# Moving the feed-forward's first 512 tokens and two weight splits out of an attention phase's drain

### What does this kernel compute?

```python
x = layer_norm(hidden, ln1_w, ln1_b)
q, k, v = x @ q_w + q_b, ctx @ k_w + k_b, ctx @ v_w + v_b     # 16 heads of 32
attn = softmax(where(mask, q @ k.T / sqrt(32), min))
hidden = (attn @ v) @ cproj_w + cproj_b + hidden
y = layer_norm(hidden, ln2_w, ln2_b)                          # the feed-forward begins here
y = gelu(y @ fc_w + fc_b) @ proj_w + proj_b                   # 512 -> 2048 -> 512
return hidden + y
```

### Which lines change?

The load of block 0, its statistics and its normalising move from body 8 to body 7 (statistics ahead of step 1, normalising ahead of step 2, GpSimd's scale and shift behind it). TensorE turns one tile at the end of each step of body 8, all through PSUM bank 0, and ScalarE and VectorE split that tile at the end of the same step. GpSimd, in body 8, makes the low halves of weight units 0 and 1, four passes of 128x512 each; VectorE keeps the other six units. The buffers of three rows and three activations change places, and the row of the output bias is loaded after the last full body. Waits that name the low halves go by the engine that makes them.

```diff
@@ -346,6 +346,8 @@
                     wait(sp, sem["dve_xn"], vf * TT + TT)
                 sp.dma_start(xin[:], rows_of(x_in, vf + 1)).then_inc(sem["x_in"], 16)
                 sp.dma_start(cin[:], rows_of(ctx_in, vf + 1)).then_inc(sem["c_in"], 16)
+            if ph.then and v == NB - 1:
+                ph.then.sync_head(sp, 0)
             if GQA and F:
 
                 wait(sp, sem["dve_mask"], vf)
@@ -402,7 +404,7 @@
                     sp.wait_ge(sem["dve_T"], item_no(v, u, ("O", 1)) + 1)
                 sp.dma_start(rows_of(x_out, vo), xo[:]).then_inc(sem["out_st"], 16)
             if ph.then and v in (NB - 1, NB):
-                ph.then.sync_head(sp, v - (NB - 1))
+                ph.then.sync_head(sp, v - (NB - 1) + 1)
 
         bodies(sp, body)
         if not ph.then:
@@ -447,8 +449,8 @@
                         nc.gpsimd.tensor_tensor(xres[:, t], xres[:, t], rows["ob"][:], ALU.add).then_inc(sem["pool_res"], 1)
             if has_ln and nxt(v):
                 norm_rows(vf + 1)
-            if ph.then and v == NB:
-                ph.then.gpsimd_head(pool)
+            if ph.then and v in (NB - 1, NB):
+                ph.then.gpsimd_head(pool, v - (NB - 1))
             if outp(v) and post_ln:
                 pool.wait_ge(sem["dve_pmv"], vo * TT + TT)
                 nc.gpsimd.tensor_tensor(pveps[:], pmv[:, :, 1], eps[:], ALU.add).then_inc(sem["pool_pve"], 1)
@@ -626,6 +628,8 @@
 
                     dve.wait_ge(sem["pe_T"], ahead(v, u))
                     norm_apply(vf + 1)
+                if ph.then and v == NB - 1 and g in (1, 2):
+                    ph.then.vector_norm(dve, g - 1)
                 sa = back_step(vf, vb, g, 2)
                 sp_ = back_step(vf, vb, g, 3)
                 for p in range(NPAIR):
@@ -922,6 +926,8 @@
                     turn_outputs(v, u, vb, g)
                 if v == 0 and g < 2 and W_T:
                     turn_weights(2 + g)
+                if ph.then and v == NB:
+                    ph.then.tensor_head(pe, g)
                 if ph.then and v == NB + 1 and g < 2:
                     ph.then.tensor_fill(pe, g)
             if F:
@@ -932,13 +938,12 @@
             if F:
                 bank_free(v, u, ("V", 1))
                 token_product("V", 1, cT, wv, NK)
+            if ph.then and v == NB:
+                ph.then.tensor_head(pe, STEPS)
             if B:
                 turn_outputs(v, u, vb, 3)
             if N:
                 turn(v, u, "c", csrc, vf + 1)
-            if ph.then and v == NB:
-                ph.then.tensor_head(pe)
-
         def turn_outputs(v, u, vb, g):
 
             bank_free(v, u, ("BT", g))
@@ -952,6 +957,8 @@
     ph.sync, ph.gpsimd, ph.scalar, ph.vector, ph.tensor = sync, gpsimd, scalar, vector, tensor
 
     ph.sem = sem
+    ph.last_turned, ph.last_normed = count(NB - 1), NB * TT
+    ph.front_evicted = count(NB)
     ph.last_front = item_no(NB - 1, 0, ("V", 1)) + 1
     ph.evicted = count(NB + 2)
     ph.pairs, ph.units = NB * STEPS * NPAIR, NB * STEPS * UNITS
@@ -1008,21 +1015,36 @@
             body(u, True)
         body(NBLK - 1, False)
 
+    N_POOL = 2
+
+    def split_done(eng, j):
+
+        if j >= N_POOL:
+            eng.wait_ge(sem["w_lo"], j - N_POOL + 1)
+        elif j >= 0:
+            eng.wait_ge(sem["w_lop"], j + 1)
+
     def load_weights(sp, j):
 
-        wait(sp, sem["w_lo"], j - 1)
+        split_done(sp, j - 2)
         sp.dma_start(stage[j % 2], wunits[j][0]).then_inc(sem[f"w_in{j % 2}"], 16)
 
     def sync_head(sp, part):
 
         if part == 0:
-            sp.wait_ge(prev.sem["pe_T"], prev.last_front)
+            sp.wait_ge(prev.sem["pe_T"], prev.last_turned)
+            sp.wait_ge(prev.sem["dve_xn"], prev.last_normed)
+            sp.wait_ge(prev.sem["pool_b"], prev.last_normed)
             sp.wait_ge(prev.sem["out_st"], 32)
             sp.dma_start(xin[:], rows4(x_in, 0)).then_inc(sem["x_in"], 16)
+            for n, src in (("g", "L0_xattn_ln2_w"), ("b", "L0_xattn_ln2_b")):
+                sp.dma_start(rows[n][:], A[src].partition_broadcast(P)).then_inc(sem["row_in"], 16)
+        elif part == 1:
+            sp.wait_ge(prev.sem["pe_T"], prev.last_front)
             load_weights(sp, 0)
-            for n, src in (("g", "L0_xattn_ln2_w"), ("b", "L0_xattn_ln2_b"), ("ob", "L0_xattn_proj_b")):
-                sp.dma_start(rows[n][:], A[src].partition_broadcast(P)).then_inc(sem["row_in"], 16)
             load_weights(sp, 1)
+            sp.wait_ge(prev.sem["dve_T"], prev.front_evicted)
+            sp.dma_start(rows["ob"][:], A["L0_xattn_proj_b"].partition_broadcast(P)).then_inc(sem["ob_in"], 16)
         else:
             load_weights(sp, 2)
             load_weights(sp, 3)
@@ -1053,19 +1075,29 @@
         pool.wait_ge(sem["pool_ve"], n + 1)
         nc.gpsimd.tensor_tensor(rstd[:], veps[:], c["half"][:, 0:T4], ALU.pow).then_inc(sem["pool_rs"], 1)
         if isinstance(n, int) and n == 0:
-            pool.wait_ge(sem["row_in"], 48)
+            pool.wait_ge(sem["row_in"], 32)
         for t in range(T4):
             pool.wait_ge(sem["dve_xn"], n * T4 + (t + 1))
             nc.gpsimd.tensor_tensor(xin[:, t], xin[:, t], rows["g"][:], ALU.mult).then_inc(sem["pool_g"], 1)
             pool.wait_ge(sem["pool_g"], n * T4 + (t + 1))
             nc.gpsimd.tensor_tensor(xin[:, t], xin[:, t], rows["b"][:], ALU.add).then_inc(sem["pool_b"], 1)
 
-    def gpsimd_head(pool):
-        nc.gpsimd.memset(eps[:], 1e-5).then_inc(sem["eps_set"], 1)
-        pool.wait_ge(sem["eps_set"], 1)
-        norm_rows(pool, 0)
+    def gpsimd_head(pool, part):
+        if part == 0:
+            nc.gpsimd.memset(eps[:], 1e-5).then_inc(sem["eps_set"], 1)
+            pool.wait_ge(sem["eps_set"], 1)
+            norm_rows(pool, 0)
+        else:
+            for j in range(N_POOL):
+                pool.wait_ge(sem["w_hi"], j + 1)
+                dst = wunits[j][1]
+                for k in range(KC):
+                    last = nc.gpsimd.tensor_tensor(dst[LO][:, k], stage[j % 2][:, k], dst[HI][:, k], ALU.subtract)
+                last.then_inc(sem["w_lop"], 1)
 
     def gpsimd(pool):
+        pool.wait_ge(sem["ob_in"], 16)
+
         def body(u, N):
             pool.wait_ge(sem["xres_in"], u * 16 + 16)
             for t in range(T4):
@@ -1077,7 +1109,7 @@
 
     def bank_of(n, t):
 
-        return B_F + t if isinstance(n, int) and n == 0 else B_T
+        return 0 if isinstance(n, int) and n == 0 else B_T
 
     def high_weights(act, j):
         act.wait_ge(sem[f"w_in{j % 2}"], 16 * (j // 2 + 1))
@@ -1094,11 +1126,10 @@
 
     def scalar_head(act, g):
 
+        if g < STEPS:
+            high(act, 0, g)
         if g in (1, 2):
             high_weights(act, g - 1)
-        if g == STEPS:
-            for t in range(T4):
-                high(act, 0, t)
 
     def scalar(act):
         high_weights(act, 2)
@@ -1150,16 +1181,14 @@
 
     def vector_head(dve, g):
 
-        if g == 0:
+        if g < STEPS:
+            low(dve, 0, g)
+
+    def vector_norm(dve, part):
+        if part == 0:
             norm_stats(dve, 0)
-        if g == 1:
+        else:
             norm_apply(dve, 0)
-            low_weights(dve, 0)
-        if g == 2:
-            low_weights(dve, 1)
-        if g == STEPS:
-            for t in range(T4):
-                low(dve, 0, t)
 
     def vector(dve):
         low_weights(dve, 2)
@@ -1190,8 +1219,7 @@
 
     def turn(pe, n, t):
 
-        if not (isinstance(n, int) and n == 0):
-            pe.wait_ge(sem["dve_x"], n * T4 + t)
+        wait(pe, sem["dve_x"], n * T4 + t)
         pe.wait_ge(sem["pool_b"], n * T4 + (t + 1))
         for k in range(KC):
             last = nc.tensor.transpose(ps[:, bank_of(n, t), k * P:(k + 1) * P], xin[:, t, k * P:(k + 1) * P], ident[:])
@@ -1233,18 +1261,21 @@
 
     FILLS = 2
 
-    def tensor_head(pe):
-
-        pe.wait_ge(prev.sem["act_exp"], prev.units)
-        pe.wait_ge(prev.sem["act_pt"], prev.pairs)
-        pe.wait_ge(prev.sem["dve_pt"], prev.pairs)
-        for t in range(T4):
-            turn(pe, 0, t)
+    def tensor_head(pe, g):
+
+        if g == 0:
+            pe.wait_ge(prev.sem["dve_T"], prev.front_evicted)
+        if g < STEPS:
+            turn(pe, 0, g)
+        else:
+            pe.wait_ge(sem["dve_x"], T4)
 
     def tensor_fill(pe, j):
 
         if j == 0:
-            pe.wait_ge(sem["dve_x"], T4)
+            pe.wait_ge(prev.sem["act_exp"], prev.units)
+            pe.wait_ge(prev.sem["act_pt"], prev.pairs)
+            pe.wait_ge(prev.sem["dve_pt"], prev.pairs)
         up(pe, 0, j)
 
     def tensor(pe):
@@ -1550,8 +1582,8 @@
 L0_AT = {"wq": 0, "wk": 16384, "wv": 32768, "xin": 49152, "cin": 53248, "norm": 57344, "xT": 61440, "cT": 69632, "E": 77824,
          "row0": 86016, "row1": 88064, "row2": 90112, "st": 92160, "V": 124928, "Pb": 129024, "PTb": 137216, "wo": 153600,
          "yT": 169984, "OTs": 178176, "y": 180224, "xres": 184320, "xo": 188416, "row3": 192512}
```

(14 more changed lines are left out.)

### What did one profiled run look like?

How to read it: one execution, slowest core, us unless ns; L and a number is a source line. 1 busy time by engine, 2 the same in 40 slices (tenths; PEclk the granted TensorE clock), 3 DMA queues, 4 the chain that set the end, 5 groups by cost and what they waited for, 6 DMA issues and landing times. The chain is left out here.

```text
span 1912.2 us, 34859 instructions
## 1 busy us (share of the span) xinstructions
PE 1730.8 (91%) x11889; PEld 1408.3 (74%) x11889; DVE 1060.2 (55%) x2932; ACT 958.5 (50%) x2488; POOL 281.9 (15%) x248
## 2 busy tenths in 40 slices
PE   4999999989999999699957899999998499999997
PEld 3787777768888888479956777777775377788885
DVE  5666666564422221134435778888887366666654
ACT  3656555553222222123225777777775156656563
POOL 3111111031321210000010001111012411111100
PEclk9999999999999999799977999999999699999999
DMA  6645555543101010313335233443431455545542
GB/s 200 171 144 165 158 165 167 153 157 126 66 1 66 0 45 0 132 66 121 110 106 146 69 94 102 108 108 74 97 80 50 160 166 160 166 154 165 166 138 83
DMA packets 129183, 220.20 MB, mean 115 GB/s; under 512 B 12397, under 2 KB 47690, under 8 KB 129098
## 3 DMA queue, kind: packets, MB, share of 16 engines
q1 hardware_dynamic: 129098, 219.09, 38.1%
HBM read 153.96 MB, written 65.08 MB: 115 GB/s over the span
## 5 line engine op out<-in xcount | busy, mean ns | idle before, releaser
L531 ACT ACTIVATE l_Pb<-ps,l_negmax 128x256 f32<-128x256 f32 x512 | 235.6, 473 | 205.1 <-DVE l_negmax L659 205.1
L636 DVE COPY l_PTb<-ps 128x512 f32<-128x512 f32 x256 | 176.3, 689 | 269.3 <-PE ps L875 269.0
L875 PEld LDWEIGHTS ps<-ident,l_Pb 128*128 128x128 f32 x2048 | 223.1, 142 | 109.9 <-issue 96.4
L875 PE MATMUL ps<-ident,l_Pb 128*128 128x128 f32 x2048 | 283.7, 282 | 6.1 <-DVE l_PTb L636 4.8
L528 ACT ACTIVATE l_Pb<-l_Pb,l_negmax 128x256 f32<-128x256 f32 x512 | 218.5, 497 | 95.8 <-DVE l_negmax L654 95.3
L825 PE MATMUL ps<-l_xT,l_wq 128*128 128x256 f32 x1152 | 215.5, 308 | 19.5 <-DVE l_E L715 6.1
L825 PEld LDWEIGHTS ps<-l_xT,l_wq 128*128 128x128 f32 x1152 | 166.4, 198 | 32.8 <-DVE l_E L715 12.8
L654 DVE CUSTOM_DVE_ANT_0 l_Pb<-ps,l_maskN 128x256 f32<-128x256 f32 x512 | 187.1, 419 | 1.0 <-issue 0.9
L1227 PE MATMUL ps<-mlp_w,mlp_gT 128*128 128x512 f32 x768 | 185.8, 391 | 0.0
L1210 PE MATMUL ps<-mlp_xT,mlp_w 128*128 128x512 f32 x768 | 183.0, 389 | 1.3 <-DVE mlp_xT L1148 1.3
L516 ACT ACTIVATE l_PTb<-ps 128x512 f32<-128x512 f32 x256 | 151.5, 592 | 58.9 <-PE ps L875 56.8
(11 more groups left out here) (167 smaller groups left out, 2402.3 us busy)
## 6 DMA issues: line engine op xcount, KB each, us to landing
split<-l_E SPq DMA_DIRECT2D x64, 512.0 KB, 2.7
l_st<-split SPq DMA_DIRECT2D x128, 256.0 KB
l_cin<-in_ctx SPq DMA_DIRECT2D x32, 512.0 KB, 5.2
l_st<-split SPq DMA_DIRECT2D x128, 128.0 KB
hidden<-l_xo SPq DMA_DIRECT2D x24, 512.0 KB, 3.1
l_xin<-hidden SPq DMA_DIRECT2D x24, 512.0 KB, 4.3
l_xres<-hidden SPq DMA_DIRECT2D x24, 512.0 KB, 4.6
l_qst<-split SPq DMA_DIRECT2D x96, 128.0 KB
```

The lines of the kernel that those rows point to most:

```text
L531: last = nc.scalar.activation(Pb[:, t, h], ps[:, B_A + t, (h % 2) * S:(h % 2 + 1) * S], ACT.Exp, bias=negmax[:, t, h:h + 1], accum_out=sum ...
L636: nc.vector.tensor_copy(PTb[:, sp_[1] % 2, 1, 2 * p:2 * p + 2, :], ps[:, B_PT + 1, :].rearrange("p (h s) -> p h s", h=2)).then_inc(sem["dv ...
L875: last = nc.tensor.transpose(ps[:, B_PT + kt, hh * S + t * P:hh * S + (t + 1) * P], Pb[:, t, 2 * p + hh, kt * P:(kt + 1) * P], ident[:])
```

### What were the times without the change?

| What | Before |
|---|---|
| Time, median of 3 runs | 1916.13 us (1912.95 to 1917.52) |
| Profiled execution: time, span | 1913.98 us, 1912.2 us |
| Busy share of the span: TensorE, VectorE, ScalarE, GpSimd | 91%, 55%, 50%, 15% |
| TensorE busy in 360 to 370 us (body 7) | 10.00 of 10 us, granted clock 1.00 |
| TensorE busy in 370 to 380, 380 to 390, 390 to 400, 400 to 410 us | 7.28, 8.44, 7.64, 6.56 us, clock 1.00, 0.83, 1.00, 0.83 |
| TensorE busy in 410 to 420, 420 to 430 us | 7.78, 10.00 us, clock 1.00 |
| Six output matmuls of the drain (L793) at 392.14 and at 403.58 us | 1.54 us, 2.65 us |
| VectorE statistics of block 0 (L1128), at 385.72 us | 2.47 us |

### What was expected?

The prediction took TensorE to be bound by slower chains feeding it in the drain: about 9 us gained, less perhaps 1, 1.5 and 1 us, leaves about 5.5 us, so 1911.0 us, range 1907.0 to 1915.0.

### Faster or slower?

The kernel needs nearly the same time, 0.4% less.

The changed kernel took 1908.39 us (median of 13 runs, 1905.4 to 1912.98) against 1916.75 us for the kernel before (median of 13, 1909.9 to 1921.47). The ratio is 0.996, with a 95% interval of 0.9948 to 0.9972: 0.004 of 1916.75 us is 7.7 us less, between 5.4 and 10.0 us.

A forecast was written before the change was run, and what follows sets the result against it.

The forecast's parts named there:

- The 4.79 us wait for the copy: Last drain step but one: TensorE's 4.79 us stand for VectorE's late copy of the transposed probabilities should go.
- the 1 us that was estimated: Drain: six matmuls run after the stall at a lower clock, 2.65 us against 1.54 us, give back about 1 us.
- The turns' 1.93 us: Tail of the drain: the sixteen turns, 1.93 us, leave it for steps with idle time.
- ScalarE's and VectorE's tile copies: Inside the steps: these copies cost perhaps 1 us of the gain.
- the last tile's copies: Before the last head outputs: TensorE waits 1.5 us for these copies, a cost.
- the first product's 1.30 us wait: First feed-forward product: its 1.30 us wait for the last turned tile's low half should go.
- Four tiles' normalising: Batch before: normalising four tiles instead of two, 3.83 us, uses up the slack and costs about 1 us.
- GpSimd's low halves come in time: Drain: eight passes of 1.3 us from about 397, first quarter's half ready at about 403, before the first product.
- The feared case: GpSimd passes of 3.20 us delay the first product, normalising stalls the batch before: about 1920 us; slower by over 0.2%: 0.07.
- About 5.5 us in all: Whole kernel: about 5.5 us of gain remain after the costs and reach the end through a solid row of matmuls.

### Why was the prediction right in direction and total, and wrong in one step?

The main cause of the measured outcome is that block 0's statistics and normalising left VectorE's queue in the drain. Before, the copy that feeds TensorE's transposes stood behind 3.83 us of normalising and 3.35 us of a low half, and TensorE waited 4.79 us. With the load, statistics and normalising moved alone, turns and low halves left as they were, the wait fell to 1.81 us and the kernel took 1912.32 us, ratio 0.9965 (0.9951 to 0.9978); the whole change has 0.996 (0.9948 to 0.9972). GpSimd's scale and shift moved along, and the low half ahead of the copy then took 2.29 us instead of 3.35 us. From the last product of the last full body to the output product behind the first up product it took 35.16 us with the normalising moved alone, 35.60 us with the whole change, and 41.00 us before. Of these 5.84 us 2.98 us are that wait; 1.0 us is the six matmuls behind it, which took 1.63 us instead of 2.65 us at a lower clock, and 0.93 us a wait for the division of the last head outputs, which is gone too.

The other two parts nearly cancel. With GpSimd's low halves added and the tiles still turned at the end, that stretch fell from 35.16 to 32.56 us, and the kernel took 1905.91 us, ratio 0.9928 (0.9914 to 0.9942). Turning one tile per step through bank 0, which is the only difference from there to the changed kernel, put it back to 35.60 us, 3.04 us longer. About 0.6 us of that is a first up product at a lower clock (3.47 us against 2.86 us). These lengths are of one profiled execution each and scatter by up to 1.5 us; the timed ratio of 0.9928, too, lies apart from 0.9965 and 0.996, which lie together. No run turned the tiles in the steps through another bank, or with ScalarE's high half elsewhere, so how the 3.04 us divide is read from the traces and not shown by an experiment.

Point by point:

- *The 4.79 us wait for the copy goes.* Right: the eight transposes run in one row. The six matmuls that had followed the stall at a low clock took 1.64 us after 2.65 us, the 1 us that was estimated.
- *The turns' 1.93 us leave the tail and lie in steps with idle time; hiding them is a gain.* Wrong, and the step that failed. The steps had no idle time where the turns were put: from the turn of a step's head outputs to the next head outputs TensorE took 0.75 us with a tile turned between and 0.31 us without, and up to the last head outputs the drain is 1.31 us longer than with the turns at the end (25.27 against 23.96 us). The fourth tile held up the turn of the last head outputs by 2.37 us more (4.04 against 1.67 us). The tail behind gave back only 1.25 us (2.82 against 4.07 us), though 1.93 us of turns and a wait of 1.02 us had left it: with the turns at the end, 0.85 us of them had run while TensorE would have waited for VectorE to divide the last head outputs. In the changed kernel 0.76 us of that wait lies bare, and the turn of the divided outputs behind it ran at a lower clock (1.97 us against 1.04 us).
- *ScalarE's and VectorE's tile copies cost perhaps 1 us inside the steps.* The size was about right and the reason was not: what the first three steps lost, 1.31 us, is mainly TensorE's turns, and TensorE waits for no tile copy there. That this term stood in for a cost of the turns which had been put at nothing is luck, and it helped the total.
- *TensorE waits about 1.5 us for the last tile's copies before the last head outputs; the first product's 1.30 us wait goes.* The place was right and the size too small. The last tile and the last head outputs share PSUM bank 0, so TensorE waits 0.41 us to turn the tile and then 1.90 us until ScalarE and VectorE have taken the tile from the bank: 2.31 us. Some 0.5 us of it is a piece that the prediction did not have: ScalarE, which had waited for the third tile, made a weight quarter's high half (1.90 us) and the copy of the last head outputs first, and came to the tile at 406.27, though it had been turned at 405.75. The wait ahead of the first product is gone, but these are new.
- *Four tiles' normalising costs the last full body about 1 us.* Right: 44.78 us against 43.92 us, 0.86 us.
- *GpSimd's low halves come in time.* Right: eight passes of 1.26 to 1.29 us, the first half ready at about 405, 2 us later than forecast, and the first product at 410.47. The feared case, passes of 3.20 us, did not come. The Trainium skill, page "SBUF — State Buffer", section "SBUF: two separate sides", states that VectorE and GpSimd contend for a shared port pair, among other cases when a VectorE operation has both inputs in SBUF and the GpSimd operation reads SBUF. The trace agrees at both ends: VectorE's low half, with both inputs in SBUF, took 3.35 us beside GpSimd and 2.29 us without it, while beside the eight passes VectorE had mostly operations that read PSUM. The page "GPSIMD Engine Reference", section "Engine selection", puts two-input operations on GpSimd at about twice VectorE's time, again by the Trainium skill; here it was 5.01 us for a half against 2.29 us.
- *About 5.5 us in all.* The profiles show 5.3 us in the stretch, by the means of three executions before (41.00, 42.54, 41.08) and two after (35.60, 36.89), less 0.86 us in the full body: about 4.4 us. The timed gain is 7.7 us (5.4 to 10.0 us). The 1908.39 us lie in the forecast range of 1907.0 to 1915.0 us, 2.6 us below its likeliest value.

What stays open: some 3 us of the timed gain do not show in the profiles. They lie in no other part of the kernel: outside the last full body and this stretch, the profiled executions took 1827.3, 1824.3 and 1829.1 us with the kernel before and 1826.2 and 1826.8 us with the changed kernel, and their whole spans differ by 4.8 us on average (1912.4 against 1907.6 us). So the 3 us lie between the timed medians and these few executions. A higher mean granted clock goes with some of the gains. Over 13 executions each it was 0.9618 for the kernel before, as timed beside the experiments, and 0.9652 for the changed kernel, timed apart from them; beside the former it was 0.967 with GpSimd's low halves and the turns at the end, which also gained more by the time (13.8 us) than in its stretch (41.54 - 32.56 = 9.0 us, less 0.9 us in the full body). With the normalising moved alone it was 0.9624, hardly higher, at a gain of 6.7 us. Whether the change raises the clock elsewhere or the executions only scatter was not settled.

### What carries over to other kernels?

Before moving small TensorE work out of a tail, look at what it stands between: as far as the next instruction would wait for another engine anyway, the work is filler, and taking it out pays nothing there. Look also at where it lands: here the steps had no idle time for it, and a tile that shared a PSUM bank with the next item added a wait. What pays is to take long pieces out of the queue of the engine that the waits name, here 3.83 us ahead of a 0.68 us copy, and to put them where that engine has slack. A change in three parts is worth taking apart even when it is faster: here one part carried the gain, one added 2.6 us and one took 3.0 us back.

### What did the hardware show that was not expected?

The same twelve matmuls of the first up product took 2.86 to 4.52 us from their start to the next product with code that differs little. The single matmuls took 389 or 776 ns in the changed kernel, at the two levels of the clock (2.4 and 1.2 GHz). From the start to the next product it was 2.86 and 4.43 us in two executions of the kernel before, 3.47 and 4.52 us in two of the changed one. In the changed kernel the granted clock was 0.92 in 400 to 410 us, where TensorE was busy 6.79 of 10 us, and 0.91 in 410 to 420 us, where it was busy throughout:

```profile
400.00:410.00 10.00, 6.79 (x56) 4.79 (x49) 3.93 (x8) 4.56 (x7) 8.82 (x8) 0.92 0.43 159
410.00:420.00 10.00, 10.00 (x43) 8.35 (x42) 2.07 (x3) 7.84 (x8) 3.62 (x3) 0.91 0.45 158
```

These are the rows by stretch of the changed kernel: busy us of TensorE, its weight loads, VectorE, ScalarE and GpSimd with counts, then the granted clock, the DMA share and GB/s. In these rows the slower matmuls follow a stretch in which TensorE had waited, so a wait can cost more than its own length, and how much more differs from one execution to the next.
